# Gated delta rule and FP4 feed-forward: both rows' triangle levels in one step, weights prepared inside the first turns, decay sums by a transfer and a scan

## The diff under test

The levels P, XX (2 to 16), P32, the first matrix (`first`) and `diag` are done for both rows in one step, with 16 heads in a bank; X32, P64, X64 stay one row at a time. `MA` becomes `MK` for 16 heads and `MQ` for 8, `X64` and `W64` share `XW`, `vv` has one buffer. The decay products and `gm` are gone: one transpose of the gates joins `gsum`, its result is copied out, stored to DRAM (`gout`), loaded back spread over all partitions in four pieces (`gin`), and a scan on VectorE sums each piece from the row's own position on; the exponential on ScalarE now reads the buffer `E`. The feed-forward weights come in ten pieces (`wl`) inside turns -1 and 0 and are quantised (`wq`) and turned (`wt`) there; W_qkvz is loaded in four stripes behind the first x. A chain of dependent VectorE steps now waits ahead of the next step, and not behind the last one. The sixth block of `hh`, `hqT` and `wd` is padded to 128 rows. All lists of steps are written anew.

```diff
-    put("strict", r > c)
+    put("later", np.tile(r < c, (1, G)))
...
-            def step(ins):
-                count[0] += 1
-                ins.then_inc(tally.sem, 1)
-                eng.wait_ge(*tally.at(t, count[0]))
+            def behind():
+                hold.wait_ge(sem, count[0])
+                return eng
+            def step(ins):
+                count[0] += 1
+                ins.then_inc(sem, 1)
...
+                    sp.dma_start(gate_rows[par], gT[:, :]).then_inc(gates_out[par].sem, 16)
+                elif kind == "gin":
+                    g, = at
+                    hold.wait_ge(*gates_out[par].at(t, 16 - 8 * par))
+                    for x in ("kk", "kq", "kt"):
+                        hold.wait_ge(*empty(t - 1, x, g // NG, g % NG))
+                    sp.dma_start(E[:, g * G:(g + 1) * G, :], gate_rows[par, g * G:(g + 1) * G, :].partition_broadcast(P)
+                                 ).then_inc(gates_in[g].sem, 16)
...
-                    last = pe.matmul(ps[:, U:2 * U], upper, gate[:, :], start=True, stop=True)
-                elif kind == "decay":
-                    g, = at
-                    hold.wait_ge(*gm_ready.at(t, g + 1))
-                    for n in range(G):
-                        last = pe.matmul(ps[:, n * P:(n + 1) * P], gm[:, g % 2, n, :], upper, start=True, stop=True)
+                    pe.matmul(ps[:, U:2 * U], upper, gate[:, :], start=True, stop=True)
+                    last = pe.transpose(ps[0:U, 2 * U:2 * U + P], gate[:, :], ident)
...
+                elif kind == "scan":
+                    g, = at
+                    e = E[:, g * G:(g + 1) * G, :].rearrange("p u i -> p (u i)")
+                    hold.wait_ge(*gates_in[g].at(t, 16))
+                    dve.tensor_tensor_scan(out=e, data0=e, data1=later, initial=0.0, op0=ALU.add,
+                                           op1=ALU.mult).then_inc(scanned.sem, 1)
...
                 elif kind == "P":
-                    for h in range(H):
-                        for q in quads:
-                            last = pe.matmul(ps[q, col(h, S32)], MA[q, h, 1, q], XX[q, 1, h, :], start=True, stop=True)
+                    for u in range(U):
+                        for q in quads:
+                            last = pe.matmul(ps[q, wide(u)], MK[q, u, q], XX[q, 1, u, :], start=True, stop=True)
...
+            def weight(kind, at):
+                ...
+                elif kind == "wq":
+                    c, half = at
+                    home, rows, cols = chunk(c)
+                    step, behind = chain(dve, hold, w_step, 10 * c + (4 if half else 0))
+                    hold.wait_ge(w_loaded[c % 2], 16 * (c // 2 + 1))
+                    for part in (2, 3, 4) if half else (0, 1):
+                        quantise(behind, step, home, qy[0:rows, 0:cols], qm[0:rows, 0:cols], amax[0:rows, :, :], cols, home, part)
```

```diff
-        kq.0.0@1 conv.2+1@0 ks.0.0@7 qs.0.0@4 conv.3+1@6 XX.0.2@1 conv.4+1@3 P.0.4@4 conv.5+1@5 conv.6+1@2 xq.0-1@1
-        ks.0.1@6 XX.0.4@1 gate.0.0-1@4 P.0.8@1 sumsq.0.0+1@4 kq.0.1@7 XX.0.8@1 conv.7+1@0 P.0.16@1 sumsq.0.1+1@5
+        kk.1.1@4 conv.0+1@5 wt.8@2 conv.1+1@7 z.1.1@6 conv.2+1@4 vt.0.0@3 ba+1@0 conv.3+1@6 ks.0.0@3 kq.0.0@1 P.2@0
+        qs.0.0@2 XX.2@0 conv.4+1@1 P.4@5 conv.5+1@0 qs.0.1@4 wt.9@7 XX.4@5 conv.6+1@2 P.8@4 kt.0.1@7 sumsq.0.0+1@6
...
+        proj.0-1 scan.2 wq.7.1 o.1.0-1 o.1.1-1 ds.1.0-1 tap.10.0 wt.6 tap.10.1 norm.1-1 down.0-2 wq.8.0 tap.10.2
+        gated.1-1 wq.8.1 tap.11.0 norms tap.11.1 down.1-2 tap.11.2 ln2-2 scan.3 out-2 kk.0.0 wt.7 ds.1.1-1 kt.0.0
```

More of the change, by code:

```diff
@@ L26 @@
 ILAST = I - (IT - 1) * P
+WP = 88
 QB = 16
@@ L43 @@
 LEVELS = [2, 4, 8, 16]
-CONST = {"ident": (0, P), "upper": (P, P), "strict": (2 * P, P), "first": (3 * P, S32)}
+CONST = {"ident": (0, P), "upper": (P, P), "later": (2 * P, G * P), "first": (6 * P, S32)}
 for _n, _s in enumerate(LEVELS):
-    CONST[f"level{_s}"] = (3 * P + S32 * (_n + 1), S32)
-CONST_COLS = 3 * P + S32 * (len(LEVELS) + 1)
+    CONST[f"level{_s}"] = (6 * P + S32 * (_n + 1), S32)
+CONST_COLS = 6 * P + S32 * (len(LEVELS) + 1)
 def constants():
@@ L86 @@
[L86 to L90, removed]
@@ L102 @@
-    "DVE": """
[L103 to L112, removed]
+        ds.1.0-1@2 sumsq.3.0@4 down.0-2@6 z.0.0@1 hq.1.0-2@0 conv.22@5 sumsq.3.1@6 hq.1.1-2@2 conv.23@4 ds.1.1-1@0
@@ new lines @@
+        sumsq.2.1+1@5 o.1.1@7""",
+    "ACT": """
+        conv.23 silu.8 hT.1.0-1 z.0.0 silu.9 hT.1.1-1 decay.3 silu.10 z.0.1 xT+1 conv.0+1 z.1.0 conv.1+1 silu.11 z.1.1
+        conv.2+1 vt.0.0 gexp+1 conv.3+1 qs.0.0 XX.2 conv.4+1 silu.0+1 conv.5+1 qs.0.1 silu.1+1 XX.4 sumsq.0.0+1 vt.0.1
+        conv.6+1 XX.8 conv.7+1 conv.8+1 xq.0-1 conv.9+1 XX.16 gate.0.0-1 silu.2+1 P32 silu.3+1 gate.0.1-1 X32.0 diag
+        P64.0 X32.1 X64.0 conv.10+1 conv.11+1 y.0.0 y.0.1 sumsq.0.1+1 gsum+1 xq.1-1 vt.1.0 conv.12+1 conv.13+1
+        gate.1.0-1 silu.4+1 conv.14+1 vt.1.1 norm.0 gate.1.1-1 hq.0.0-1 conv.15+1 sumsq.1.0+1 conv.16+1 hq.0.1-1 qs.1.0
+        sumsq.1.1+1 conv.17+1 P64.1 silu.5+1 qs.1.1 X64.1 conv.18+1 hT.0.0 silu.6+1 hT.0.1 sumsq.2.0+1 silu.7+1
+        decay.0+1 conv.19+1 decay.1+1 conv.20+1 y.1.0 y.1.1 conv.21+1 decay.2+1 sumsq.2.1+1 norm.1 sumsq.3.0+1 hq.1.0-1
+        conv.22+1 hq.1.1-1 sumsq.3.1+1""",
@@ L269, in post_ln_delta_ffn @@
         conv_scaled = tally("conv_scaled", 3 * H)
-        conv_tapped = tally("conv_tapped", 3 * H * (HALO - 1))
+        conv_tapped = [tally(f"conv_tapped{k}", 3 * H) for k in range(HALO - 1)]
         silu_done = tally("silu_done", 3 * H // 2)
@@ L274, in post_ln_delta_ffn @@
         gate_exp = tally("gate_exp", 2)
-        gm_ready = tally("gm_ready", NB * NG)
+        gates_out = [tally(f"gates_out{i}", 8) for i in range(2)]
+        gates_in = [tally(f"gates_in{g}", 16) for g in range(NB * NG)]
+        scanned = tally("scanned", NB * NG)
+        decay_exp = tally("decay_exp", NB * NG)
         egn_ready = tally("egn_ready", 1)
@@ L296, in post_ln_delta_ffn @@
         stored = tally("stored", 16)
-        taps = [at for t, kind, at, _ in program(ORDER["DVE"]) if t == 0 and kind == "tap" and at[1] < HALO - 1]
-        def tapped(t, j, k):
-            return conv_tapped.at(t, 2 * taps.index((j // 2, k)) + j % 2 + 1)
         def mixed(par, j, n=1):
-            return qk[:, par, j:j + n, :, :] if j < 2 * H else vv[:, par, j - 2 * H:j - 2 * H + n, :, :]
+            return qk[:, par, j:j + n, :, :] if j < 2 * H else vv[:, j - 2 * H:j - 2 * H + n, :, :]
         def half_before(t, b):
@@ L316, in view, with quantise @@
             return a.rearrange("p (b h) -> p b h", b=NB)
-        def quantise(eng, step, src, y, m, scale, cols, dst, part):
-            n = cols // QB
+        def quantise(behind, step, src, y, m, scale, cols, dst, part):
+            n, rows = cols // QB, src.shape[0]
             def blocks(a):
@@ L343, in quantise, with chain @@
             else:
-                step(eng.tensor_tensor(y, y, m, ALU.add))
-                step(eng.tensor_tensor(y, y, m, ALU.subtract))
-                step(eng.tensor_tensor(blocks(dst), blocks(y), wide(0), ALU.mult))
-        def chain(eng, tally, t, first):
+                step(behind().tensor_tensor(y, y, m, ALU.add))
+                step(behind().tensor_tensor(y, y, m, ALU.subtract))
+                step(behind().tensor_tensor(blocks(dst), blocks(y), wide(0), ALU.mult))
+        def chain(eng, hold, sem, first):
@@ L361, in quantise_part @@
             n, src, cols = ((0, x1[:, :, :].rearrange("p b c -> p (b c)"), NB * C) if kind == "quant_x" else
-                            (at[0] + 1, hh[:, :], I))
-            before = 10 * n + min(2 * part, 7)
-            if part in (0, QUANT_PARTS - 1):
-                eng.wait_ge(*quant.at(t, before))
-            quantise(eng, chain(eng, quant, t, before)[0], src, qy[:, 0:cols], qm[:, 0:cols], amax, cols,
-                     src if n else qy[:, 0:cols], part)
-        w_loaded = sem("w_loaded")
@@ L382, in post_ln_delta_ffn @@
-        wgt = wtmp[:, 0:WT].rearrange("p (w i c) -> p w i c", w=2, i=IT)
-        wdt = wtmp[:, WT:WT + 2 * I].rearrange("p (k i) -> p k i", k=CB)
-        n_loads = 15
+                            (at[0] + 1, hh[:, 0:I], I))
+            step, behind = chain(eng, hold, *quant.at(t, 10 * n + min(2 * part, 7)))
+            quantise(behind, step, src, qy[:, 0:cols], qm[:, 0:cols], amax, cols, src if n else qy[:, 0:cols], part)
+        small_loaded = sem("small_loaded")
+        wqkvz_loaded = [sem(f"wqkvz_loaded{i}") for i in range(4)]
@@ L386, in post_ln_delta_ffn, with chunk @@
+        wo_loaded = sem("wo_loaded")
+        wo_ready = sem("wo_ready")
+        w_loaded = [sem(f"w_loaded{i}") for i in range(2)]
+        w_step = sem("w_step")
+        nega_exp = sem("nega_exp")
+        n_small = 5
+        def chunk(c):
+            rows, shape = (WP, [2, C]) if c < 8 else (P, [1, I])
+            cols = shape[0] * shape[1]
```

(185 more changed lines are left out.)

336 lines of the change are left out of this document (135 added, 201 removed).

## The computation

```python
qkvz = x @ W_qkvz                      # per head: q, k, v, z of 128 each
b_, a_ = split(x @ W_ba)
q, k, v = silu(causal_conv(concat(q, k, v), conv_w))      # 4 taps per channel
beta, g = sigmoid(b_), -exp(A_log) * softplus(a_ + dt_bias)
q, k = l2norm(q) * DK ** -0.5, l2norm(k)
# chunk by chunk, g summed along the chunk:
decay = tril(exp(g[i] - g[j]))
tri = tril(beta * k @ k.T * decay, -1)
Tm = solve_triangular(I + tri, I)
v_n = Tm @ (beta * v) - Tm @ (beta * k * exp(g)) @ S
out = (q * exp(g)) @ S + tril(q @ k.T * decay) @ v_n
S = S * exp(g_last) + (k * exp(g_last - g)).T @ v_n
h = norm_weight * rmsnorm(out) * silu(z)
x = layernorm(x + h @ W_out)
# feed-forward; fq: each 16 values scaled by max / 6 and rounded to the FP4 grid
u = silu(fq(x) @ fq(w_gate).T) * (fq(x) @ fq(w_up).T)      # 704 wide
x = layernorm(x + fq(u) @ fq(w_down).T)
```

## The kernel as it stood

| | before |
|---|---|
| median of the runs | 3832.14 us |
| profiled execution | 3835.51 us, span 3833.7 us |
| TensorE products busy | 3683.7 us (96%) |
| TensorE weight loads busy | 3025.8 us (79%) |
| VectorE / ScalarE / GpSimd busy | 2718.9 (71%) / 2298.6 (60%) / 1085.2 us (28%) |
| chain that ended last | PE 83%, DVE 12%, issue 1%, POOL 1%, ACT 1% |
| mean granted TensorE clock | 0.991 of full speed |

### Profiler output for the unedited kernel

One profiled execution on the slowest core, in us unless ns is written; L12 is line 12 of the kernel. 1 busy time (PEld: TensorE's weight loads), 2 busy tenths in 40 slices (PEclk: granted clock), 3 DMA queues, 4 the chain that ended last, 5 costly groups with the idle time before them and its releaser, 6 DMA issues.

```text
span 3833.7 us, 136243 instructions
## 1 busy us (share of the span) xinstructions
PE 3683.7 (96%) x58148; PEld 3025.8 (79%) x58148; DVE 2718.9 (71%) x7473; ACT 2298.6 (60%) x7523; POOL 1085.2 (28%) x971
## 2 busy tenths in 40 slices
PE   2999999999999999999999999999999999999985
PEld 1788888888888888888888888888888888888874
DVE  5767777777767777767877667877767877767753
ACT  1666666666666666666666666666666666666641
POOL 0222322232322232322232322232322233322222
PEclk9999999999999999999999999999999999999997
DMA  2000000000000000000000000000000000000000
GB/s 87 2 5 8 7 2 8 8 8 8 8 2 8 8 8 8 8 3 8 8 8 8 8 7 4 8 8 8 8 8 3 8 8 8 8 8 3 8 5 6
DMA packets 25024, 33.26 MB, mean 9 GB/s; under 512 B 4963, under 2 KB 23779, under 8 KB 24163
## 3 DMA queue, kind: packets, MB, share of 16 engines
q1 hardware_dynamic: 24418, 24.54, 2.0%
HBM read 16.15 MB, written 8.39 MB: 6 GB/s over the span
## 4 chain that ended last, share of the span: by engine, by line
PE 83%; DVE 12%; issue 1%; POOL 1%; ACT 1%; DMA 0%; DVEq 0%; POOLq 0%; ACTq 0%
PE bank L522 15%; PE bank L668 9%; PE bank L654 6%; PE bank L567 5%; PE bank L627 5%; PE bank L679 5%; PE bank L551 4%; PE bank L592 4%; PE bank L584 3%; PE bank L529 3%; PE bank L645 3%; PE bank L639 3%; PE bank L633 3%; DVE qk L925 3%; PE bank L545 2%; PE bank L620 2%
## 5 line engine op out<-in xcount | busy, mean ns | idle before, releaser
L522 PE MATMUL bank<-xT,wq 128*128 128x262 f32 x3072 | 833.9, 398 | 12.6 <-DVE qk L925 9.9
L925 DVE SCALAR_TENSOR_TENSOR qk<-bank,cw,qk 128x256 f32<-128x256 f32 x1536 | 639.3, 474 | 49.0 <-ACT qk L700 45.4
L522 PEld LDWEIGHTS bank<-xT,wq 128*128 128x128 f32 x3072 | 536.1, 191 | 91.0 <-DVE qk L925 13.9
L344 POOL TENSOR_TENSOR qy<-qy,qm 128x704 f32<-128x704 f32 (+1 forms) x96 | 148.5, 1547 | 1610.3 <-DVE qm L342 1610.3
L925 DVE SCALAR_TENSOR_TENSOR vv<-bank,cw,vv 128x256 f32<-128x256 f32 x768 | 333.0, 477 | 205.1 <-ACT vv L700 201.4
L668 PE MATMUL bank<-wgu,xqT 128*128 128x352 f32 x1024 | 361.1, 476 | 1.2 <-DVE hh L1097 0.7
L1051 DVE SCALAR_TENSOR_TENSOR vt<-bank,eg,vt 128x128 f32<-128x128 f32 x512 | 143.5, 343 | 215.0 <-PE bank L627 215.0
L742 ACT ACTIVATE bank<-bank 128x128 f32<-128x128 f32 x1024 | 275.3, 270 | 32.4 <-PE bank L529 28.8
L700 ACT ACTIVATE vt<-bank,nk 128x128 f32<-128x128 f32 x512 | 146.2, 370 | 215.8 <-PE bank L575 215.8
L567 PE MATMUL bank<-qk 128*128 128x128 f32 x2048 | 272.4, 276 | 1.5 <-DVE ks L1032 1.5
L627 PE MATMUL bank<-S,qk 128*128 128x128 f32 x2048 | 272.3, 279 | 0.0
(11 more groups left out here) (164 smaller groups left out, 7802.6 us busy)
## 6 DMA issues: line engine op xcount, KB each, us to landing
xin<-in_L_attn_x_dram SPq DMA_DIRECT2D x32, 256.0 KB, 2.9
out_dram<-x SPq DMA_DIRECT2D x32, 256.0 KB, 3.2
wq<-in_L_attn_W_qkvz_dram SPq DMA_DIRECT2D x2, 2048.0 KB
wo<-in_L_attn_W_out_dram SPq DMA_DIRECT2D x1, 1024.0 KB
qk<-in_L_ffn_w_down_dram SPq DMA_DIRECT2D x1, 704.0 KB
qk<-in_L_ffn_w_gate_dram SPq DMA_DIRECT2D x1, 640.0 KB
qk<-in_L_ffn_w_up_dram SPq DMA_DIRECT2D x1, 640.0 KB
cst<-in_constants_dram SPq DMA_DIRECT2D x1, 272.0 KB
```

The lines of the kernel that those rows point to most:

```text
L522: last = pe.matmul(ps[:, 0:NB * (HALO + P)], wq[:, k, col:col + D], xT[:, par, k, :, :], start=(k == 0), stop=(k == CB - 1))
L925: dve.scalar_tensor_tensor(out=a, in0=src[:, :, k:k + P], scalar=cw[:, j, k:k + 1], in1=a, op0=ALU.mult, op1=ALU.add).then_inc(conv_tapped ...
```

## Expected

The prediction took TensorE to bound the steady part. From 3832 us it subtracted 105 (decay products), 25 (joint levels) and 35 (start), giving 3667 us, between 3595 and 3745.

## Measured

The kernel now needs 0.96% more time.

The changed kernel takes 3871.11 us (median of 4 runs, 3862.39 to 3876.3) against 3833.79 us before: ratio 1.0096, 95% interval 1.0072 to 1.012. It is slower by 1%, where 3667 us had been forecast.

What follows compares the result with a forecast made beforehand.

Steps and rivals of the forecast that it cites:

- the strongest way to end slower: Levels and decay chain: too little fills TensorE's waits and decay comes late; 6 us a turn, about 3860 us; slower 0.05.
- a joint chain with too little beside it: Levels of both rows: one long chain leaves TensorE too little to fill its waits; part of the 3860 us case, slower 0.05.
- a decay chain that comes late through the transfers: Gate sums through DRAM: the decay arrives late for its first use; part of the 3860 us case, slower 0.05.
- TensorE bounds the kernel, and the decay products taken off it are worth 105 us: Steady part: TensorE busy 1,809.8 of 1,820 us; removing 32 decay records a turn gains 105 us.
- The scans stood off the path as expected: VectorE in each turn: four scans of 0.7 to 1.2 us each fit into some 30 us of slack.
- The joint levels give back up to 70 us of idle time without a releaser, or nothing: Level groups on TensorE: half as many groups could end half the unexplained idle time; 25 us counted.
- its worst case: Level groups: if the idle gap belongs to the records, nothing is gained.
- a price of a group or of a record: Idle 64.9 and 79.5 us before level groups: if per group, 70 us goes; if per record, nothing.
- the upper case: Level groups: if the idle gap belongs to the group, half of it, 70 us, goes.
- The start gives 35 us: Start: TensorE stands 65.2 us for weights; moving their preparation into turns -1 and 0 gains 35 us.
- Turn -1 was to grow by 30 us: Turn -1, bound by VectorE: weight preparation beside the taps lengthens it by some 30 us.
- The sum: Whole kernel: 3832 less 105 for decay, 25 for levels and 35 for the start gives 3667 us.

## Looking back

### Why the prediction was wrong

The main cause: doing the levels of both rows in one step packs the small products so closely that TensorE runs through its instructions faster than they arrive. In the changed kernel 204 gaps on TensorE end 1.0 to 1.7 us after a block of 256 instructions has landed, 231.9 us together; before there were 15, 6.9 us. A level group of 128 records of 32x32 products is 256 instructions, one whole block, and by itself runs in 1.36 us (10.6 ns a record). In the stretch of the levels a block took 3.5 us in the changed kernel. Before, the levels of one row at a time came in half as large groups with more of the large products between them, a block lasted 5.06 us, and TensorE stood for 0.28 us in a stretch. The gaps took back what the change gained: 123 us for the decay products and some 67 us for the fewer groups.

The time landed beside 3860 us, which the prediction had given for the strongest way to end slower, but not for its reason. That was a joint chain with too little beside it and a decay chain that comes late through the transfers. The decay was not late: VectorE stood for 0.2 us in all ahead of `MK`, the first matrix made with it. The chain was not the limit either. With 200 us of other products put into the middle of the groups, which lengthens that chain, the kernel took 3914.5 us, 43 us more. With 512 small instructions a turn added inside the levels it took 4170.4 us, with the same ones outside them 4010.7 us. Work was cheap there, and instructions were dear.

Point by point:

- **TensorE bounds the kernel, and the decay products taken off it are worth 105 us.** Right. With as many products put back the kernel took 3993.9 us, 123 us more. The scans stood off the path as expected (154 us of VectorE, 1.2 us each; ScalarE waited for them for 12.3 us in all).
- **The joint levels give back up to 70 us of idle time without a releaser, or nothing; 25 us counted.** This step failed: its worst case was nothing, and the supply of instructions stood in it as free. The idle time ahead of those products (64.9 and 79.5 us of the weight loads before) was read as a price of a group or of a record. A price of a group there is, about 0.2 us by the starts of the records, and ten groups of small products a turn in place of twenty saved some 67 us, near the upper case. But the idle time grew to 109.0 and 169.6 us, since the denser products outran their instructions: TensorE stands 6.7 us longer in a turn, about 214 us in 32 turns. The sign of it in the trace is idle time without a releaser in the middle of a run of ready products. With the second row's level products left out the time fell by 364 us, 174 us of it for the products.
- **The start gives 35 us.** Too high. The first x is turned 64.5 us earlier (at 11.2 and not 75.7 us), but turn -1 takes 104 us and not 54, the turn after it 6 us more: 8.5 us are left. Turn -1 was to grow by 30 us and grew by 50, with VectorE busy for 91.9 of 104 us and the granted clock at 0.72.
- **The sum.** A steady turn went from 114.70 to 116.26 us. TensorE stands 6.7 us longer in it, the decay products are 3.8 us less, and the ten groups fewer 2.1 us less. Half clock costs up to 1.4 us (below). That makes up to +2.2 us, and +1.56 us was measured; where the other 0.6 us went was not traced. The 29 periods from the third turn's x to the last one's make +45 us, the start -8.5 us, the end of the last turn -9.5 us: +27 us, the difference of the two profiled spans.

Where only the cutting of the groups was tried, each in two halves with another step between, the kernel took 3845.6 us. The gaps without a releaser fell from 211 to 61 us, but 67 us of waits on VectorE and ScalarE came up, and the eight groups more a turn cost some 53 us. Whether the length of one burst counts or the number of instructions in the whole stretch stays open. A kernel that spreads the joint levels over more of the turn, which should bring the rest of the forecast, was not tried.

### What to carry to other kernels

Small products are cheap in time but not in instructions: count the instructions of an engine per stretch and hold them against the rate at which that stretch is fed, here 256 instructions in 3.5 us on TensorE. Idle time with no releaser inside a group of ready products points to the supply, and putting such groups closer together makes it worse, even when it halves the number of steps. Fewer and larger groups do save something, here about 0.2 us of TensorE for each group of small products. Before work is taken off an engine, look whether the stretch that gets denser has the instructions for it.

### What the runs showed of the hardware

TensorE gets its instructions in blocks of 16,384 bytes, 256 instructions each. A block's transfer takes 1.1 us (median), in the 204 gaps TensorE went on 1.4 us after the landing (median), and close stretches of the levels ran at 3.5 to 3.6 us a block in the changed kernel (29.5 us for 2163 instructions) and with more small products inside (38.0 us for 2675). The Trainium skill, page "Runtime: NRT & Kernel Launch", section "Instruction fetch mechanics", states blocks of 16 KiB with 256 instructions, and the traces agree (450 blocks for 115,203 instructions). The same section of the Trainium skill says that crossing a block costs one queue update, "mostly hidden", and that fetching is hidden behind the time of issuing an instruction. This case doesn't agree: 231.9 us of gaps ended behind a landing.

Going from large products to a group of small ones and back took TensorE about 0.2 us, in both kernels alike. In the steady part the products of the convolution start 0.224 us apart (medians), the first small one starts 0.312 us after the last of them, and the next large one 0.121 us after the last small one, where small ones come every 10.6 ns. Eight groups of 16 small products a turn, set outside the levels, agree: 0.55 us each, where their work alone is 0.34 us.

The gaps cost clock as well. In the steady part TensorE was granted the full level (2.4 GHz) throughout before the change. In the changed kernel the grant fell to half (1.2 GHz) for 3.4 to 10.2 us in most turns, once from 1993.1 to 2000.0 us, in the stretch of the levels: a gap of 2.3 us had ended at 1991.4 us, and the next one ended at 1995.9 us. From 300 to 3500 us this makes 78.5 us at half, so at most 39 us lost. With the gaps filled by other products there was none, with more small products inside the levels 341 us.
